# Local attention: projection nine tiles ahead, the norm and rotation of a chunk over four tiles, cosine product on GpSimd

### What is the reference?

```python
q = (x @ Wq.T).reshape(bsz, seqlen, H, HD).transpose(0, 2, 1, 3)
k = (x @ Wk.T).reshape(bsz, seqlen, KVH, HD).transpose(0, 2, 1, 3)
v = (x @ Wv.T).reshape(bsz, seqlen, KVH, HD).transpose(0, 2, 1, 3)
q = _rms_norm(q)
k = _rms_norm(k)
q = _apply_rotary(q, cos, sin)      # concat(v1 * cos + v2 * sin, -v1 * sin + v2 * cos)
k = _apply_rotary(k, cos, sin)
q = q * q_gain[None, :, None, None]
mask = (pos[:, None] >= pos[None, :]) & (pos[:, None] - pos[None, :] < WINDOW)
scores = jnp.einsum('bhqd,bhkd->bhqk', q, k_full) * scale
att = jax.nn.softmax(jnp.where(mask, scores, finfo.min), axis=-1)
y = jnp.einsum('bhqk,bhkd->bhqd', att, v_full)
y = jnp.einsum('bpitd,poi->bpotd', yp, pair_mix)   # then @ Wo.T, added to x
```

### Which lines change?

`FRONT` goes from 8 to 9 tiles. The squares of chunk c + 2 and their mean go to t = 3, with the statistics of the layer norm of chunk c + 4; root, scales and the scaling of chunk c + 1 go to t = 0. The rotation is split in three: the product with the cosine goes from VectorE to GpSimd, behind the scaling and with a semaphore of its own; the two products with the sine (`cross`) are on VectorE at t = 1; the sums that write `d_qp` and `d_kp` (`rotate`) stay on VectorE at t = 2. The second half of the layer norm (`normalise`) goes from t = 3 to t = 2, behind `rotate`. TensorE's order inside a slot stays: transpose of the input of tile i + `FRONT`, scores, keys, queries.

```diff
--- before.py
+++ after.py
@@ -1066,7 +1066,7 @@
     SAFE = 60.0
     NT = NC * TPC
     TPB = CPB * TPC
-    FRONT = 2 * TPC
+    FRONT = 2 * TPC + 1
     LAST = 3
     QW = REP * W
 
@@ -1124,7 +1124,7 @@
         s_w, s_set, s_pre = sem("d_w_loaded"), sem("d_set"), sem("d_prepared")
         s_dve, s_rms = sem("d_dve_steps"), sem("d_rms_steps")
         s_xt, s_xT, s_proj, s_qkv = sem("d_x_turned"), sem("d_xT_ready"), sem("d_projected"), sem("d_qkv_ready")
-        s_sq, s_ms, s_rt, s_rr, s_nrm, s_rope = sem("d_squares"), sem("d_mean_square"), sem("d_root"), sem("d_scales_ready"), sem("d_normed"), sem("d_rotated")
+        s_sq, s_ms, s_rt, s_rr, s_nrm, s_cos, s_rope = sem("d_squares"), sem("d_mean_square"), sem("d_root"), sem("d_scales_ready"), sem("d_normed"), sem("d_cosine_ready"), sem("d_rotated")
         s_qt, s_qT, s_kt, s_kT = sem("d_q_turned"), sem("d_qT_ready"), sem("d_k_turned"), sem("d_kT_ready")
         s_s, s_exp, s_md, s_mp = sem("d_scores"), sem("d_exp"), sem("d_masked_vector"), sem("d_masked_pool")
         s_pv, s_y, s_yt, s_yr, s_yn = sem("d_pv"), sem("d_y_copied"), sem("d_y_turned"), sem("d_y_sums"), sem("d_y_normed")
@@ -1182,14 +1182,17 @@
                 pool.wait_ge(s_rope, START + c)
                 pool.tensor_tensor(nrm[:, :, :].rearrange("p t (h e) -> p (t h) e", e=HD), qk[:, c % 2].rearrange("p t (h e) -> p (t h) e", e=HD),
                                    ss[:, 4].rearrange("p t h -> p (t h)").unsqueeze(2).to_broadcast([P, TPC * NHD, HD]), ALU.mult).then_inc(s_nrm, 1)
+                pool.wait_ge(s_nrm, START + c + 1)
+                pool.tensor_tensor(t1[:, :, :].rearrange("p t (h e) -> p t h e", e=HD), nrm[:, :, :].rearrange("p t (h e) -> p t h e", e=HD),
+                                   tab[:, c % CPB, :, 0:HD].unsqueeze(2).to_broadcast([P, TPC, NHD, HD]), ALU.mult).then_inc(s_cos, 1)
 
             for i, t, c in slots():
-                if t == 0 and chunk(c + 1):
-                    squares(c + 1)
+                if t == TPC - 1 and chunk(c + 2):
+                    squares(c + 2)
                 if tile(i):
                     pool.wait_ge(s_exp, START + 2 * i + 2)
                     masked(pool, i, 2).then_inc(s_mp, 1)
-                if t == 1 and chunk(c + 1):
+                if t == 0 and chunk(c + 1):
                     scale(c + 1)
 
         @block.scalar
@@ -1244,7 +1247,7 @@
                     copy_x(i + FRONT)
                 if tile(i):
                     exps(i)
-                if t == 1:
+                if t == 0:
                     if chunk(c + 1):
                         root(c + 1)
                     if 0 < c + 3 < NC:
@@ -1260,7 +1263,7 @@
 
         @block.vector
         def _(dve):
-            RMS, ROT = 2, 3
+            RMS, ROT = 2, 2
             rms = [Steps(dve, s_rms, RMS + ROT, c) for c in range(NC)]
             ln = [Steps(dve, s_dve, Norm.STEPS, c) for c in range(NC)]
 
@@ -1277,16 +1280,18 @@
                 dve.wait_ge(s_nrm, START + c)
                 dve.tensor_tensor(ss[:, 4], ss[:, 3], g20[:, :].unsqueeze(1).to_broadcast([P, TPC, NHD]), ALU.mult).then_inc(s_rr, 1)
 
-            def rotate(c):
+            def cross(c):
                 v = lambda a: a[:, :, :].rearrange("p t (h e) -> p t h e", e=HD)
                 cs = lambda lo, hi: tab[:, c % CPB, :, lo:hi].unsqueeze(2).to_broadcast([P, TPC, NHD, hi - lo])
                 half = HD // 2
                 dve.wait_ge(s_nrm, START + c + 1)
-                rms[c].mark(dve.tensor_tensor(v(t1), v(nrm), cs(0, HD), ALU.mult))
                 rms[c].mark(dve.tensor_tensor(v(t2)[:, :, :, 0:half], v(nrm)[:, :, :, half:HD], cs(HD, HD + half), ALU.mult))
                 rms[c].mark(dve.tensor_tensor(v(t2)[:, :, :, half:HD], v(nrm)[:, :, :, 0:half], cs(HD + half, 2 * HD), ALU.mult))
+
+            def rotate(c):
                 rms[c].wait()
                 rms[c].end()
+                dve.wait_ge(s_cos, START + c + 1)
                 dve.wait_ge(s_kt, START + c)
                 dve.wait_ge(s_qt, count((c - 1) * TPC))
                 for t in range(TPC):
@@ -1348,16 +1353,18 @@
                     add(i - 3)
                 if tile(i - 2):
                     norm_y(i - 2)
-                if t == 0:
-                    if chunk(c + 1):
-                        mean_squares(c + 1)
-                    if 0 < c + 3 < NC:
-                        norm.statistics(dve, c + 3, ln[c + 3], k.x_all[:, c + 3])
+                if t == TPC - 1:
+                    if chunk(c + 2):
+                        mean_squares(c + 2)
+                    if 0 < c + 4 < NC:
+                        norm.statistics(dve, c + 4, ln[c + 4], k.x_all[:, c + 4])
+                if t == 0 and chunk(c + 1):
+                    scales(c + 1)
                 if t == 1 and chunk(c + 1):
-                    scales(c + 1)
+                    cross(c + 1)
                 if t == 2 and chunk(c + 1):
                     rotate(c + 1)
-                if t == TPC - 1 and 0 < c + 3 < NC:
+                if t == 2 and 0 < c + 3 < NC:
                     norm.normalise(dve, c + 3, ln[c + 3], k.x_all[:, c + 3], s_xt, (c + 3) * TPC)
                     ln[c + 3].end()
```

### What does the profiler show before the change?

The page is one execution under the profiler, slowest core; times in us unless marked ns, Lnnn a source line. Parts: engine busy times, 40 slices in busy tenths (PEclk is TensorE's granted clock), DMA queues, the critical chain, the costliest instruction groups (busy, mean ns, idle before and its releaser), DMA issues. The chain is left out here.

```text
span 2974.5 us, 39996 instructions
## 1 busy us (share of the span) xinstructions
PE 2599.9 (87%) x14180; PEld 1176.7 (40%) x14180; DVE 2184.0 (73%) x3944; ACT 1430.8 (48%) x1856; POOL 897.4 (30%) x894
## 2 busy tenths in 40 slices
PE   4827999999999999999997999999985777678887
PEld 2502222222222222222221666666653554455555
DVE  3958999999999999999995444444424666487776
ACT  2404777777777777777776222222213554322221
POOL 2821321331232132132212222222233444233332
PEclk7957999999999999999998999999997888889999
DMA  8382051232305132230002100000000000000000
GB/s 160 124 142 48 22 86 30 46 56 54 62 16 86 30 55 47 58 58 22 23 30 106 66 22 22 22 22 22 1 18 1 1 1 1 31 8 14 8 15 15
DMA packets 97443, 122.73 MB, mean 41 GB/s; under 512 B 17600, under 2 KB 79680, under 8 KB 96480
## 3 DMA queue, kind: packets, MB, share of 16 engines
q1 hardware_dynamic: 95776, 114.93, 16.7%
q0 software_dynamic: 1088, 4.19, 1.3%
q10 hardware_dynamic: 384, 1.05, 0.3%
HBM read 87.82 MB, written 31.52 MB: 40 GB/s over the span
## 5 line engine op out<-in xcount | busy, mean ns | idle before, releaser
L598 DVE TENSOR_REDUCE b_max<-b_ps_m 128x1 f32<-128x512 f32 x2048 | 1319.5, 686 | 63.8 <-PE b_ps_m L644 53.8
L574 ACT ACTIVATE b_p<-b_ps_s 128x1024 f32<-128x1024 f32 x1024 | 992.5, 1021 | 360.2 <-PE b_ps_s L665 360.0
L678 PE MATMUL b_ps_o<-b_p,v_all 128*17 128x512 f32 x4096 | 539.9, 599 | 7.6 <-POOL b_p L541 7.6
L665 PE MATMUL b_ps_s<-b_q,b_k 99*128 99x512 bf16 (+3 forms) x2432 | 536.7, 350 | 0.8 <-ACT b_p L574 0.2
L644 PE MATMUL b_ps_m<-b_mk,b_mq 64*128 64x512 bf16 x2048 | 410.6, 396 | 99.6 <-DVE b_max L598 67.7
L541 POOL TENSOR_TENSOR b_p<-b_p,b_e 128x512 f32<-128x512 f32 (+1 forms) x304 | 319.9, 1069 | 516.1 <-ACT b_p L574 503.8
L644 PEld LDWEIGHTS b_ps_m<-b_mk,b_mq 64*128 64x128 bf16 x2048 | 101.9, 93 | 723.2 <-DVE b_max L598 658.9
L931 DVE SCALAR_TENSOR_TENSOR x_all<-c_ps_o,c_we,x_all 128x256 f32<-128x256 f32 x256 | 123.8, 484 | 295.1 <-PE c_ps_o L1023 295.1
L665 PEld LDWEIGHTS b_ps_s<-b_q,b_k 99*128 99x128 bf16 x2432 | 187.5, 98 | 247.7 <-ACT b_p L574 113.4
L819 POOL TENSOR_TENSOR c_hidden<-c_relu 128x512 f32<-128x512 f32 x144 | 149.3, 1039 | 416.5 <-ACT c_relu L848 416.5
L848 ACT ACTIVATE c_relu<-c_ps_h 128x512 f32<-128x512 f32 x144 | 86.0, 597 | 369.2 <-PE c_ps_h L1015 288.6
(11 more groups left out here) (219 smaller groups left out, 2499.6 us busy)
## 6 DMA issues: line engine op xcount, KB each, us to landing
b_q<-qk_parts SPq DMA_DIRECT2D x384, 64.0 KB
qk_parts<-a_parts SPq DMA_DIRECT2D x32, 384.0 KB, 2.9
b_k<-qk_parts SPq DMA_DIRECT2D x48, 256.0 KB, 9.6
b_mk<-qk_parts SPq DMA_DIRECT2D x64, 128.0 KB, 5.5
attention_out<-b_o SPq DMA_DIRECT2D x32, 256.0 KB, 2.5
c_o<-attention_out SPq DMA_DIRECT2D x8, 1024.0 KB, 5.0
b_mq<-qk_parts SPq DMA_DIRECT2D x56, 128.0 KB, 9.4
c_w<-in_w SPq DMA_DIRECT2D x2, 2304.0 KB, 13.3
```

Of the source, the lines that this page charges most:

```text
L574: act.activation(pp[:, n % RING], ps_s[:, pi], ACT.Exp).then_inc(s_exp, 1)
L598: dve.tensor_reduce(mx4[:, u % 2, row, kc:kc + 1], ps_m[:, slot_of(n) % MAXBUF], AX.X, ALU.max).then_inc(s_red, 1)
L665: last = pe.matmul(ps_s[:, pi, h, lo:hi], kk[:, g % 2, 2 * pi + h, kt * P:(kt + 1) * P], qq[:, u % 2, side, 2 * pi + h, lo:hi], start=True ...
L678: last = pe.matmul(ps_o[VW * j:VW * j + VR, :], k.v_all[:, g // NG * KT + kt, g % NG * HG + j], pp[:, (2 * t + j // 2) % RING, j % 2], sta ...
```

### How long did it take before?

| what | value |
|---|---|
| time, median of 3 runs (lowest, highest) | 2980.96 us (2975.04, 2983.54) |
| profiled execution, its own time | 2976.34 us |
| profiled execution, span | 2974.5 us |
| granted TensorE clock over the span | 0.941 of full speed |
| TensorE, VectorE, ScalarE, GpSimd busy | 87%, 73%, 48%, 30% |
| scalings to `d_nrm` (line 1183), first and last of eight start | 2265.5 us, 2511.7 us |
| TensorE idle before line 1382, until `d_kp` is written (line 1295) | 40.9 us in 8 waits |
| from one tile's scores (line 1374) to the next, slots t = 0, 1, 2 of one chunk | 6.29, 7.87, 7.07 us |
| both exponentials of a tile (line 1201), copies of the keys (lines 1211, 1212) | 1.94 us; 0.60 and 0.22 us |
| scaling on GpSimd (line 1183) | 2.37 us |
| mask on GpSimd (line 1157), most tiles | 2.4 to 2.95 us |
| layer norm: `d_rstd` (line 113), four `d_xhat` (line 117) | 0.17 us, 1.38 us together |

### What did the forecast say?

Slot order, not a full engine, was taken as the bound: five chunk changes at 19.6 to 22.3 us against 23.0, two saving 4 to 6 each, sum 12 to 28, taken as 15: 2966 us, between 2949 and 2984.

### Did it help?

New time over old: 1.0026, so close to no change.

| kernel | time, median | lowest, highest | ratio to before, 95% interval |
|---|---|---|---|
| before | 2980.86 us (16 runs) | 2974.06, 2983.54 | |
| after | 2988.53 us (16 runs) | 2983.33, 2991.09 | 1.0026 [1.0018, 1.0034] |

What follows compares the result with a forecast made beforehand.

Steps and rivals of the forecast that it cites:

- GpSimd has room for the cosine product: Moving the 2.02 us cosine product off VectorE's t = 2: GpSimd has about 17 us of work in a 37 us chunk.
- some 3.6 us earlier: At t = 2, with cosine (2.02 us) and sine products (1.6 us) out of VectorE, the keys would be written 3.6 us earlier.
- The sums take 4.0 us: VectorE's rotation sums at t = 2 were put at 4.0 us, ahead of the layer norm's first tile at 0.7 us.
- The wait ahead of the scores: TensorE, done at about 6.0 us, idles about 3.7 us for the layer norm's first tile; t = 2 lasts about 10.2 us.
- the moved table loads: The table loads were said only to move by a slot, with no gain or loss put on them.
- t = 3: Keys ready, but their ScalarE copy behind the exponentials moves the queries 3 us: 9.4 us at full clock, some 12 otherwise.
- The last two chunk changes: The last two of seven chunk changes have no input ahead, so no early wait, and save 4 to 6 us each.
- The strongest way to slower: Waits for transposed input and copied keys keep half clock through t = 3; the slot pair takes 25 us, total 2990; slower 0.17.

### Why was the prediction wrong?

The prediction said 2966 us, between 2949 and 2984, faster; 2988.53 us was measured, 7.7 slower than before. **The main cause:** the change puts GpSimd instructions beside VectorE instructions that GpSimd shuts out, the squares of the next-but-one chunk above all, and puts what TensorE needs first behind the VectorE work that is stretched by that. With GpSimd's squares alone moved behind its mask the kernel took 2969.89 us, 18.6 less; with the layer norm's second half put ahead of the sums as well, 2955.07; and with the cosine product back on VectorE too, 2943.16, 43 to 45 us less than the change as made (by the ratios to before and by the medians). That last kernel is 34.6 us faster than the kernel before, measured beside it: the rest of the change gains more than the 15 us that were forecast for the whole. Which part of the rest gains it was not measured.

- **"GpSimd has room for the cosine product": the step that failed.** It was read from busy time, 17 us of a chunk of 37 (the trace has 15.5 us of 37), and the price of running beside VectorE was put at nothing, for the cosine product and for the moved squares (18.6 us, by their order with the mask alone). GpSimd did have the time, but VectorE did not have it at the same moment. Beside the cosine product VectorE's mask took 3.13 us instead of 1.21 and a sine product 3.51 instead of 0.82. The 2.02 us taken from VectorE (1.49 of it work, the rest the end of a GpSimd mask) came back as stretched instructions; the cosine alone put back on VectorE saved 10.7 us.
- **The keys "some 3.6 us earlier": nearly right.** They were written 10.2 us after the scores of t = 2, instead of 13.3 before. That gain was lost elsewhere.
- **"The sums take 4.0 us" (with the write of the keys): taken for VectorE's own time.** In the kernel before the four sums took 3.57 us since a GpSimd mask ran beside them; beside an idle GpSimd they take 1.43. The figure should have been split into 1.4 of work and the rest of waiting, and then the question asked which GpSimd instruction would stand there next. It was the squares, moved to the head of t = 3, and the sums took 4.46 us.
- **The wait ahead of the scores: right, and mis-sized.** The prediction had TensorE idle 3.7 us before the transposes of the input and t = 2 last 10.2 us; measured were 4.4 and 11.45. Slots t = 0 and t = 1 came out as the moved table loads said (7.88 and 7.08). But together they are 0.8 us longer than before (6.29 and 7.87), since the second load went from t = 2 to t = 1; the prediction compared t = 2 and t = 3 alone and so counted each of these chunks 0.8 us too well.
- **t = 3: right at its slow end.** It was put at 9.4 us at full clock and some 12 at half; 11.4 to 12.9 were measured, with the granted clock at 0.50 after the wait, so that t = 2 and t = 3 together took 22.9 to 24.4 us where 19.6 to 22.3 were forecast and 22.6 to 23.2 measured before. Where the waits were short, with the squares later and the norm first, it took 9.09 us at a granted clock of 1.00.
- **The last two chunk changes**, put at 4 to 6 us of gain each, gave 2.2 and 1.4: there is no input to wait for there, but the squares or the masks still stretch the sums and the write of the keys (2.56 us instead of 0.41 in one of them).
- **The fill was left out of the sum.** It lost 6.2 us. The cosine product and the squares fall there on the sine product and the sums, which accounts for 3.4 us up to the keys. Some 2 us more lie ahead of that, where a projection ran at half clock that had run at full clock before; why the clock rises later there stays open, as one of the edited kernels with the cosine product still on GpSimd had it rise early again.
- **The first chunk was counted like the four after it**, at a gain of 0.7 to 3.4 us each. It lost 6.6 us: about its t = 2 the two sine products took 3.52 and 2.97 us, VectorE's mask 3.37 and the write of the keys 2.54 (0.82, 0.82, 1.21 and 0.41 undisturbed). With the squares later, the norm first and the cosine on VectorE it took 30.21 us (30.72 before, 37.33 after the change). The four chunks after it lost 2.5, 1.3, 0.7 and 0.9 us, the last of them without the stretched slot of the kernel before.
- **The strongest way to slower**, two waits close together that keep the clock at half through t = 3, put at 2990 us, is near what happened in the later chunks. But half clock was the result and the stretched instructions the reason: with the squares later and the norm first, t = 3 took 9.09 us in three of four later chunks.

The Trainium skill, page "SBUF — State Buffer", section "Who interferes with whom", says that a VectorE instruction with two SBUF inputs contends with a GpSimd instruction that reads SBUF. Of VectorE's 2-port modes the same section says that whoever issues first has the shared pair of ports for the whole instruction, and the other is fully blocked. The trace agrees with the first, and shows the full block for two SBUF inputs as well: the sums, the masks and the sine products were stretched to the end of the GpSimd instruction beside them (four sums 1.43 us with GpSimd idle, 4.46 beside a mask and the squares), and the copies and sums out of PSUM weren't.

### What carries over to other kernels?

Before work goes to an idle GpSimd, list which VectorE instructions with both inputs in SBUF, or which `tensor_scalar` on SBUF, will run at that moment; in these runs the ones that started behind a GpSimd instruction were held until it ended, and free time on GpSimd says nothing about it. The same instruction with very different durations in one trace (0.4 and 2.5 us for a 128x256 sum) is how the collision shows: in these traces it appears as busy time of the held engine, not as a wait. And where an engine takes its work in order, what the busiest chain needs first goes ahead of longer work in that order.

### What did the runs show of the hardware?

A small VectorE instruction is held as long as a large one. In the kernel with the squares behind the mask, a `tensor_scalar` over 128x4 started just after a mask on GpSimd (timeline, t = 0):

```profile
2321.72 2.34 POOL L1157 TENSOR_TENSOR d_pd<-d_pd,d_mask 128x1024 f32<-128x1024 f32 x1 [3.47 <-ACT d_pd L1204]
2321.77 2.31 DVE L109 TENSOR_SCALAR d_var_eps<-d_mean_var 128x4 f32<-128x4 f32 x1
```

It takes 0.17 us elsewhere and here 2.31, to the end of the mask, and that slot lasted 11.06 us instead of 7.87, since VectorE's next copy and the layer norm's root on ScalarE stood behind it. The kernel before has one such slot too (12.29 us instead of 7.87, with 2.29 us for the same line). GpSimd is held as well where VectorE comes first: in the fill the cosine product, which started 0.04 us after a sine product of 0.82 us on VectorE, took 3.53 us, and 2.90 in a later chunk with no such product ahead of it.
